# A mixture-of-experts layer in three phases: tokens scattered to expert lists in DRAM, tiles of one expert each, and a gather

## The chip, the core and the metric

One core of a Trainium2 chip runs the whole layer for 16 batches of 256 tokens of width 256. The metric is device microseconds of one execution, the median of several runs. The engines are TensorE (PE), VectorE (DVE), ScalarE (ACT), GpSimd (POOL) and SyncE (SP, which only issues DMAs here); each works through its own instructions in order, and they meet at semaphores.

## What is computed

The reference, cut to what matters (all float32):

```
x  = x + attention(layernorm(x), ctx)          # 16 heads of 16, 4 key groups, rope, masked softmax
u0 = layernorm(x)
u  = u0 + silu(pw @ depthwise_conv3(u0))       # the router's and the experts' input
logits = u @ router_w + router_b               # 8 experts
top_v, top_i = top_k(logits, 2);  top_w = softmax(top_v)
ye  = silu(einsum('bsd,eod->bseo', u, expert_w) + expert_b)      # every expert, 256 -> 256
moe = (sum over the two chosen experts of top_w * ye) @ out_w + out_b
h   = rmsnorm(u + moe, norm_w)
out = x + h + up(gelu(down(h)))                # 256 -> 64 -> 256
```

Only two of the eight `ye` of a token count, the others get weight zero.

## The kernel before

Tokens stand as 2 tiles of 128 partitions a batch. Matmuls that have to be near float32 are done as three (`mm3`): each operand is split into a float32r part `hi` (a copy on ScalarE) and the rest `lo` (a subtraction on VectorE or GpSimd), and hi*hi, hi*lo and lo*hi are summed in PSUM.

One software pipeline runs over the batches (`pipeline` calls each engine's `body(b, p)`, unrolled at both ends, a loop of two batches in the middle). Body b works on four batches at once: loads, layernorm, and the query and key projection of b+1 (flag `Fr`), attention of b (`A`), output projection, second layernorm, convolution and router of b-1 (`M1`), and experts, combination, and the feed-forward part of b-2 (`M2`, its last matmul in `M3`). The order of the parts on each engine is written out by hand in `body`. The parts that the change touches:

- Attention: `scores` (L1010) fills the two banks `sc` by chunks for `maxima` (L753); the negated maxima (`mx_t`, three bf16 terms) are transposed, copied to `mT` and sent by a DMA on SyncE's queue (L364) into rows of `q_stack`; then `scores_T` (L1027) fills the same banks for the exponentials (`exp_chunk`, L536), and `values` (L1042) multiplies by V. `scores` of the next batch waits for all exps of this one (`exp_ready`).
- Experts: `experts` multiplies the 2 token tiles by all 8 experts, in 8 chunks of 512 columns, each 6 matmuls and one for the bias, spread between the score chunks. ScalarE applies Silu (`ys_chunk`, L529), VectorE sums the weighted results (`combine`, L769), with a weight of zero for experts not chosen.
- After it: transposes of the sum, `moe_out`, the squares (L667), `ms` (L474) and `rstd` (L477) on GpSimd, `h` (L925), `down`, Gelu (L692), `up`, and the sum `y` (L848).

The heart of the expert part on TensorE:

```python
for k in range(NK):
    at = slice(ec * 512, (ec + 1) * 512)
    mm3(e_bank[e % 2], u_hi[:, p, k, q * P:(q + 1) * P], u_lo[:, p, k, q * P:(q + 1) * P],
        w_k(w_hi, "experts")[:, k, at], w_k(w_lo, "experts")[:, k, at], k == 0, False)
bias(e_bank[e % 2], B_EXPERTS + ec * 512, 512).then_inc(S["ex_mm"], 1)
```

Of the kernel before, what the change touches and what calls it, by code (L numbers as in the profile page):

```python
# [21 lines left out]
P = 128  # L22
# [14 lines left out]
ST_ROWS = MAX_ROW + 3  # L37
# [15 lines left out]
B_COLS = B_ROUTER + NE  # L53
BC_EXPERTS, BC_MOE_OUT, BC_UP, BC_ROUTER = 0, NE * D // P, NE * D // P + D // P, NE * D // P + 2 * D // P
BC_COLS = BC_ROUTER + 1
POOL_CONSTS = 11

WORK_COLS = 2 * NG * 2 * T + 2 * 2 * T + 9 * NT * D + 8 * D + T
CHUNKS = 8
Q_DMAS, K_DMAS = 2 * len(Q_TERMS) + 1, len(K_TERMS) + 1  # L60
# [15 lines left out]
def build(nc, a, out):  # L76
# [11 lines left out]
    with ctx:  # L88
# [3 lines left out]
        carved = [0]  # L92

        def carve(*dims):
            n = math.prod(dims)
            view = work[:, carved[0]:carved[0] + n]
            carved[0] += n
# [25 lines left out]
        pw_b = sb("pw_b", [P, NK])  # L123
# [42 lines left out]
        mx_r = sb("mx_r", [P, NT, NH])  # L166
        mx_t = sb("mx_t", [P, NT, P], BF16)
        mT = sb("mT", [3 * NH, T], BF16)
        probs = carve(2, NG, 2 * T)
        o_sb = carve(2, 2 * T)  # L170
        rec = sb("rec", [P, NT, NH])
        on = carve(NT, D)
# [13 lines left out]
        cv = carve(NK, T)  # L186
        cv_hi = sb("cv_hi", [P, NK, T], F32R)
        cv_lo = sb("cv_lo", [P, NK, T], F32R)
        sp_ = carve(NK, T)
        u = carve(NK, T)  # L190
        u_hi = sb("u_hi", [P, 2, NK, T], F32R)
        u_lo = sb("u_lo", [P, 2, NK, T], F32R)
        top_v = sb("top_v", [P, NT, 8])
        top_i = sb("top_i", [P, NT, 8], U32)
        top_f = sb("top_f", [P, NT, TOPK])
        top_d = sb("top_d", [P, NT])
        top_th = sb("top_th", [P, NT])
        top_w = sb("top_w", [P, TOPK, NT])
        hot = sb("hot", [P, NT, 2, NE])
        rw = sb("rw", [P, 2, NT, NE])  # L200
        ys = carve(4, 2, D)
        acc = carve(NT, D)
        sq = carve(NT, D)
# [3 lines left out]
        h = carve(NT, D)  # L207
        hx = carve(NT, D)
        hT_hi = sb("hT_hi", [P, NK, T], F32R)
        hT_lo = sb("hT_lo", [P, NK, T], F32R)  # L210
        cT_hi, cT_lo = hT_hi, hT_lo
        gl = carve(T)
        gl_hi = sb("gl_hi", [P, T], F32R)
        gl_lo = sb("gl_lo", [P, T], F32R)
        y = carve(NT, D)
# [13 lines left out]
            ln2_stats ln2_mv ln2_ve ln2_rstd ln2_neg ln2_shift xn2_ready x2T_mm z_ready tap_ready conv_step cv_hi_ready cv_lo_ready pw_mm sp_ready  # L229
            u_ready u_hi_ready u_lo_ready rt_mm topv_ready topi_ready topd_ready th_ready rw_step rw_ready  # L230
            ex_mm ys_ready comb_step cT_mm cT_hi_ready cT_lo_ready ow_mm sq_ready ms_ready rstd3_ready h_ready hx_ready
            hT_mm hT_hi_ready hT_lo_ready dn_mm gl_ready gl_hi_ready gl_lo_ready up_mm y_ready out_done dve_settled pool_settled""".split()
# [17 lines left out]
        def pipeline(eng, body):  # L250
# [9 lines left out]
            for b in (B - 2, B - 1, B, B + 1, B + 2):  # L260
                body(b, b % 2)
# [12 lines left out]
        up_late = w_late[:, W_AT["up"][0] - EARLY:W_AT["up"][1] - EARLY]  # L274
        block = ctx.enter_context(nc.Block())
# [3 lines left out]
        def _(sp):  # L279
# [27 lines left out]
            sp.dma_start(bias_c[0:NE, BC_ROUTER:BC_COLS], a["b_router"].rearrange("(p c) -> p c", p=NE)).then_inc(S["bias_in"], 16)  # L307
# [9 lines left out]
            sp.dma_start(pw_b, a["b_pw"]).then_inc(S["small_in"], 16)  # L317
# [7 lines left out]
            def bias_stack():  # L325
                sp.wait_ge(S["bias_step"], 4)
                for n in range(3):
                    for row, col, parts, cols in ((B_EXPERTS, BC_EXPERTS, P, NE * D // P), (B_MOE_OUT, BC_MOE_OUT, P, D // P),
                                                  (B_UP, BC_UP, P, D // P), (B_ROUTER, BC_ROUTER, NE, 1)):
                        sp.dma_start(bias_rows[n:n + 1, row:row + parts * cols],  # L330
                                     bias_t[n][0:parts, col:col + cols]).then_inc(S["bias_rows_in"], 16)

            def body(b, p):
# [3 lines left out]
                if live(b - 3):  # L337
                    wait(sp, "y_ready", b - 2)
                    sp.dma_start(out[b - 3], y).then_inc(S["out_done"], 16)
                if live(b + 1):  # L340
# [3 lines left out]
                    for term, ready in ((0, "t0_ready"), (1, "t1_ready")):  # L344
# [9 lines left out]
                        if term == 0:  # L354
# [3 lines left out]
                            sp.dma_start(k_stack[MASK_ROW:MASK_ROW + 1, o], mask_k).then_inc(S["k_stack_in"], 16)  # L358
                if live(b):
# [15 lines left out]
                if isinstance(b, int) and b == -1:  # L375
                    bias_stack()

            pipeline(sp, body)
            sp.wait_ge(S["out_done"], 16 * B)
# [3 lines left out]
        def _(pool):  # L383
# [25 lines left out]
            pool.wait_ge(S["id_ready"], 3)  # L409
# [15 lines left out]
            def body(b, p):  # L425
# [34 lines left out]
                if M1:  # L460
                    wait(pool, "sp_ready", 2 * m1 + 2)
                    wait(pool, "u_hi_ready", m1)
                    wait(pool, "u_lo_ready", m1)
                    g.tensor_tensor(u, z[:, :, 2:T + 2], sp_, ALU.add).then_inc(S["u_ready"], 1)  # L464
# [6 lines left out]
                if M2:  # L471
                    wait(pool, "sq_ready", 2 * m2 + 2)
                    settled(pool, "pool_settled")
                    g.tensor_scalar(ms3, ssum, 1.0 / D, RMS_EPS, ALU.mult, ALU.add).then_inc(S["ms_ready"], 1)  # L474
                    wait(pool, "ms_ready", m2 + 1)
                    wait(pool, "h_ready", 2 * m2)
# [830 lines left out]
```

## Time and profile before

| | |
|---|---|
| median of 3 runs | 842.2 us (841.02 to 843.84) |
| the profiled execution | 836.9 us |
| its span, first to last instruction | 835.1 us |
| TensorE busy (mean granted clock 0.93 of full) | 82% of the span |
| VectorE, ScalarE, GpSimd busy | 61%, 55%, 31% |
| DMA | 37.8 MB, mean 45 GB/s |

In the rows below, times are microseconds from the start of the span unless marked ns; "x8" is the number of instructions merged in a row, and what stands in brackets or behind the bar is the engine's idle time ahead of it and what ended that. PEclk is the granted clock of TensorE, 1.00 for 2.4 GHz and 0.50 for 1.2 GHz. A busy share is an average over stages with different limits. Waiting that delays nothing costs nothing, so what counts is what the last wait of a stage ends on.

### The profile page before, as it was taken

The numbers are of one execution on the slowest core, as the hardware profiler recorded it, in microseconds if no ns is written. First come the engines' busy times: TensorE is split into PE (matmuls) and PEld (weight loads), VectorE is DVE, ScalarE is ACT, GpSimd is POOL, SyncE is SP. The second block draws the span as 40 slices with busy tenths as digits, with TensorE's granted clock in tenths as the row PEclk, the third lists the DMA queues.
The fourth block names the chain that finished last, engine by engine and source line by source line (L and its number), as shares of the span: only waits on it lengthen the run. The fifth ranks groups of instructions, "written<-read, shape, count | busy, mean of one in ns | idle before, by whom it ended". The sixth has DMA issues, their size and how long they took to land.

```text
span 835.1 us, 13839 instructions
## 1 busy us (share of the span) xinstructions
PE 687.9 (82%) x4226; PEld 476.2 (57%) x4226; DVE 506.6 (61%) x1092; ACT 456.2 (55%) x727; POOL 258.8 (31%) x435
## 2 busy tenths in 40 slices
PE   3447589998979898999889798979889997978684
PEld 2312446574756575666657575656656574655553
DVE  5354738476767758574757576675847475653431
ACT  1314264756566565657565665656574656565432
POOL 4220232423325142414243241424152423212211
PEclk9558589999999999999999999999999999999886
DMA  6540313131221213131312212131313031000000
GB/s 180 122 95 18 53 35 53 35 56 45 39 63 31 43 42 52 33 65 34 63 36 44 55 32 49 36 48 46 53 33 65 9 54 22 27 2 13 0 13 13
DMA packets 49074, 37.76 MB, mean 45 GB/s; under 512 B 7856, under 2 KB 40016, under 8 KB 48912
## 3 DMA queue, kind: packets, MB, share of 16 engines
q1 hardware_dynamic: 48224, 36.95, 20.6%
q10 hardware_dynamic: 816, 0.39, 0.4%
q8 instruction: 17, 0.28, 0.1%
q14 instruction: 17, 0.14, 0.1%
HBM read 16.98 MB, written 4.21 MB: 25 GB/s over the span
## 4 chain that ended last, share of the span: by engine, by line
PE 45%; issue 15%; DVE 12%; POOL 11%; ACT 8%; DMA 5%; SPq 2%; ACTq 1%; POOLq 1%; DVEq 0%
PE e L975 8%; PE e L977 7%; PE e L976 7%; DVE mx L753 5%; DMA q_stack<-mT 4%; PE sc L1010 4%; PE e L980 4%; PE sc L1027 3%; PE g L1042 3%; DVE work L894 2%; ACT work L536 2%; POOL work L507 2%; POOL hot L498 2%; PE g L986 2%; PE e L1210 2%
## 5 line engine op out<-in xcount | busy, mean ns | idle before, releaser
L753 DVE TENSOR_REDUCE mx<-sc 128x4 f32<-128x1024 f32 x128 | 152.9, 1218 | 20.1 <-PE sc L1010 19.8
L529 ACT ACTIVATE work<-e 128x512 f32<-128x512 f32 x128 | 74.5, 594 | 109.5 <-PE e L980 109.5
L536 ACT ACTIVATE work<-sc 128x1024 f32<-128x1024 f32 x128 | 124.2, 1027 | 16.1 <-PE sc L1027 15.8
L975 PE MATMUL e<-w_hi,u_hi 128*128 128x512 f32 x256 | 113.2, 442 | 0.0
L1010 PE MATMUL sc<-k_stack,q_stack 97*128 97x256 bf16 x512 | 79.3, 285 | 35.8 <-DVE mx L753 35.7
L977 PE MATMUL e<-w_hi,u_lo 128*128 128x512 f32 x256 | 103.6, 405 | 0.0
L976 PE MATMUL e<-w_lo,u_hi 128*128 128x512 f32 x256 | 102.9, 402 | 0.0
L769 DVE SCALAR_TENSOR_TENSOR work<-work,rw 128x256 f32<-128x256 f32 x224 | 93.8, 482 | 12.1 <-ACT work L529 6.9
L1027 PE MATMUL sc<-q_stack,k_stack 100*128 100x512 bf16 x256 | 72.1, 396 | 31.9 <-DMA q_stack<-mT 20.8
L1010 PEld LDWEIGHTS sc<-k_stack,q_stack 97*128 97x128 bf16 x512 | 49.9, 102 | 56.9 <-DVE mx L753 43.2
L1042 PE MATMUL g<-work,v_aug 128*32 128x512 f32 x512 | 69.9, 618 | 2.9 <-ACT work L536 2.8
L745 DVE TENSOR_TENSOR hT_lo<-e,hT_hi 128x512 fp32r<-128x512 f32 x32 | 22.1, 692 | 81.8 <-ACT hT_hi L540 81.8
L980 PE MATMUL e<-bias_rows,ones_b 128*128 128x512 bf16 (+1 forms) x192 | 70.2, 365 | 0.0
L1027 PEld LDWEIGHTS sc<-q_stack,k_stack 100*128 100x128 bf16 x256 | 20.0, 99 | 80.1 <-ACT work L536 41.2
L459 POOL TENSOR_TENSOR cv_lo<-work,cv_hi 128x512 fp32r<-128x512 f32 x16 | 20.7, 1295 | 131.5 <-ACT cv_hi L540 131.5
L977 PEld LDWEIGHTS e<-w_hi,u_lo 128*128 128x128 f32 x256 | 49.3, 193 | 11.3
L976 PEld LDWEIGHTS e<-w_lo,u_hi 128*128 128x128 f32 x256 | 49.7, 194 | 6.3
L975 PEld LDWEIGHTS e<-w_hi,u_hi 128*128 128x128 f32 x256 | 49.3, 192 | 6.8
L925 DVE SCALAR_TENSOR_TENSOR work<-e,rstd,norm_w 128x256 f32<-128x256 f32 x32 | 14.0, 480 | 60.2 <-POOL rstd L477 60.2
L464 POOL TENSOR_TENSOR work<-z,work 128x512 f32<-128x512 f32 x16 | 21.7, 1355 | 84.7 <-ACT work L638 84.7
L540 ACT ACTIVATE onT_hi<-g 128x512 fp32r<-128x512 f32 x16 | 9.6, 598 | 59.2 <-PE g L986 59.2
L980 PEld LDWEIGHTS e<-bias_rows,ones_b 128*128 128x128 bf16 x192 | 19.0, 99 | 38.2 <-issue 36.6
(180 smaller groups left out, 1590.3 us busy)
## 6 DMA issues: line engine op xcount, KB each, us to landing
q_stack<-qk_t SPq DMA_DIRECT2D x186, 64.0 KB
xin<-in_x_tok SPq DMA_DIRECT2D x16, 256.0 KB, 3.0
ctxin<-in_ctx_T SPq DMA_DIRECT2D x16, 256.0 KB, 3.0
xres<-in_x_tok SPq DMA_DIRECT2D x16, 256.0 KB, 3.9
out_y<-work SPq DMA_DIRECT2D x16, 256.0 KB, 2.0
k_stack<-qk_t SPq DMA_DIRECT2D x96, 32.0 KB
work<-in_w_experts SPq DMA_DIRECT2D x1, 2048.0 KB, 9.5
rope_q<-in_rope_q SPq DMA_DIRECT2D x1, 512.0 KB, 4.5
```

What stands on the lines that cost most here:

```text
L529: s.activation(ys[:, e % 4].rearrange("p a d -> p (a d)"), e_bank[e % 2], ACT.Silu).then_inc(S["ys_ready"], 1)
L536: s.activation(probs[:, r % 2, 2 * (c % 2):2 * (c % 2) + 2].rearrange("p g n -> p (g n)"), sc[c % 2], ACT.Exp).then_inc(S["exp_ready"], 1)
L745: v.tensor_tensor(flat(dst), src, flat(hi).bitcast(F32), ALU.subtract).then_inc(S[done], 1)
L753: v.tensor_reduce(mx[:, q, R * g:R * g + R], sc[(c + 1) % 2].rearrange("p (r n) -> p r n", r=R), axis=AX.X, op=ALU.max).then_inc(S["max_re ...
L769: v.scalar_tensor_tensor(acc[:, q], src, weight, acc[:, q], ALU.mult, ALU.add).then_inc(S["comb_step"], 1)
L975: t.matmul(dst, l_hi, r_hi, start=start, stop=False)
L976: t.matmul(dst, l_hi, r_lo, start=False, stop=False)
L977: return t.matmul(dst, l_lo, r_hi, start=False, stop=stop)
L980: return t.matmul(dst, ones_b, bias_rows[:, at:at + n], start=False, stop=stop)
L1010: last = t.matmul(sc[(c + 1) % 2][:, r * T:(r + 1) * T], q_stack[0:S_ROWS, p, R * g + r, q * P:(q + 1) * P], k_stack[0:S_ROWS, p, g], star ...
L1027: last = t.matmul(sc[c % 2][:, i * 512:(i + 1) * 512], k_stack[0:ST_ROWS, p, g, kt * P:(kt + 1) * P], q_stack[0:ST_ROWS, p, R * g + 2 * ha ...
L1042: last = t.matmul(g_bank[half][32 * g:32 * g + 32], v_aug[:, p, kt, g], probs[:, r % 2, g], start=(kt == 0), stop=(kt == NT - 1))
```

## The change

The experts are no longer multiplied for all tokens. The kernel runs in three phases over all batches.

1. The old pipeline without experts and feed-forward part. `u` is made token by token (the convolution's pointwise matmul is turned round, its bias becomes a matmul), transposed for the router, and the router runs one body later (in `M2`). From the two chosen experts of each token a 0/1 matrix `picked` is made; a matmul with a strictly triangular matrix counts the tokens ahead of each in its expert's list, and a running base is added. GpSimd then scatters each tile of 128 rows twice, by four indirect DMAs a batch, into `x_rows` in DRAM, where each expert has a region. `u` and the attention's result `x1` go to DRAM too. The maxima keep two bf16 terms instead of three, and their copy into `q_stack` is issued by ScalarE.
2. VectorE works out from the lists' lengths which rows and which expert each of 72 tiles of 128 rows takes. SyncE loads a register for each tile and with it the tile's rows; TensorE loads registers with the expert's column in the weights. Two tiles make a pair: 8 transposes, a split into hi and lo, 14 matmuls, Silu, and a store to `y_rows` by GpSimd.
3. For each batch GpSimd gathers the four sets of 128 rows from `y_rows`; the two results of a token are weighted and summed, and the rest of the layer follows in a pipeline of three steps.

The diff, cut to what the text speaks of:

```diff
@@ SyncE, phase 1
-                if live(b - 3):
-                    wait(sp, "y_ready", b - 2)
-                    sp.dma_start(out[b - 3], y).then_inc(S["out_done"], 16)
+                if live(b - 2):
+                    wait(sp, "u_ready", b - 1)
+                    sp.dma_start(u_dram[b - 2], u_tok[:, p]).then_inc(S["u_out"], 16)
...
-                    wait(sp, "mT_ready", b + 1)
-                    sp.dma_start(q_stack[MAX_ROW:MAX_ROW + 3, p], mT).then_inc(S["m_rows_in"], 16)
...
@@ SyncE, phases 2 and 3
+            sp.wait_ge(S["tab_ready"], 1)
...
+            sp.wait_ge(S["rows_out"], 64 * B)
+            for i in range(PAIRS):
+                wait(sp, "tT_mm", i - SLOTS + 1)
+                for half in range(2):
+                    row = sp.value_load(rows_u[0:1, 2 * i + half:2 * i + half + 1], min_val=0, max_val=ROWS - P)
+                    sp.dma_start(xt[:, i % SLOTS, half], x_rows[bass.ds(row, P)]).then_inc(S[f"tile_in{i % SLOTS}"], 16)
+            for c in range(B):
+                if c + 2 < B:
+                    back(c + 2)
+                wait(sp, "y_ready", c + 1)
+                sp.dma_start(out[c], y[:, c % 2]).then_inc(S[f"out_done{c % 2}"], 16)
@@ GpSimd, phase 1
+                if M2:
+                    wait(pool, "pos_step", 4 * m2 + 4)
...
+                    for q in range(NT):
+                        for k in range(TOPK):
+                            g.indirect_dma_start(x_rows, bass.IndirectOffsetOnAxis(ap=idx_u[:, q * TOPK + k:q * TOPK + k + 1], axis=0),
+                                                 u_tok[:, p, q], None).then_inc(S["rows_out"], 16)
@@ GpSimd, phases 2 and 3
+            for i in range(PAIRS):
+                wait(pool, "yt_ready", i + 1)
+                g.dma_start(y_rows[2 * P * i:2 * P * (i + 1)].rearrange("(h p) d -> p h d", p=P),
+                            yt[:, i % SLOTS]).then_inc(S[f"tile_out{i % SLOTS}"], 16)
...
+            def gather(c):
+                wait(pool, "acc_ready", 2 * (c - 1))
+                for n in range(NT * TOPK):
+                    g.indirect_dma_start(yg[:, c % 2, n], None, y_rows, ...
+            gather(0)
+            gather(1)
+            for c in range(B):
+                wait(pool, "sq_ready", 2 * c + 2)
...
+                g.tensor_scalar(ms3, ssum, 1.0 / D, RMS_EPS, ALU.mult, ALU.add).then_inc(S["ms_ready"], 1)
...
+                g.tensor_tensor(rstd3, ms3, minus_half, ALU.pow).then_inc(S["rstd3_ready"], 1)
+                if c + 2 < B:
+                    gather(c + 2)
@@ ScalarE, phases 1 and 3
+                    s.dma_start(q_stack[MAX_ROW:MAX_ROW + MAX_TERMS, p], mT).then_inc(S["m_rows_in"], 16)
...
+            def first_half(c):
+                wait(act, f"yg_in{c % 2}", 64 * (c // 2 + 1))
+                wait(act, "acc_ready", 2 * (c - 1))
+                for q in range(NT):
+                    s.activation(first[:, c % 2, q], yg[:, c % 2, q * TOPK], ACT.Identity, bias=zero_c[:, 0:1],
+                                 scale=top_w[:, 0, NT * c + q:NT * c + q + 1]).then_inc(S["first_ready"], 1)
+            first_half(0)
+            for step in range(B + 1):
+                c, d = step, step - 1
+                if step + 1 < B:
+                    first_half(step + 1)
+                if c < B:
...
+                    copy(flat(cT_hi[c % 2]), bank(c, 0), "cT_hi_ready")
...
@@ TensorE, phase 2
+            turn(0)
+            for i in range(PAIRS):
+                cols = [pe.value_load(cols_u[0:1, 2 * i + half:2 * i + half + 1], min_val=0, max_val=(NE - 1) * D)
+                        for half in range(2)]
+                if i + 1 < PAIRS:
+                    turn(i + 1)
+                wait(pe, "xl_ready", i + 1)
+                wait(pe, "yt_ready", i - 1)
+                for half in range(2):
+                    to = e_bank[i % 2][:, half * D:(half + 1) * D]
+                    pick = bass.ds(cols[half], D)
+                    for k in range(NK):
+                        l_hi, l_lo = (x[i % 2][:, k, half * P:(half + 1) * P] for x in (xh, xl))
+                        mm3(to, l_hi, l_lo, w_k(w_hi, "experts")[:, k, pick], w_k(w_lo, "experts")[:, k, pick], k == 0, False)
+                    t.matmul(to, ones_b, bias_rows[:, pick], start=False, stop=True).then_inc(S["tl_mm"], 1)
```

## Rows read from the trace of the kernel before

**Rows 1.** The page, part 1: busy us of each engine, share of the span, instructions.

```profile
PE 687.9 (82%) x4226; PEld 476.2 (57%) x4226; DVE 506.6 (61%) x1092; ACT 456.2 (55%) x727; POOL 258.8 (31%) x435
```

**Rows 2.** The timeline of SyncE's queue: start, us, queue, line, copy.

```profile
57.77 0.80 SPq L364 DMA_DIRECT2D q_stack<-mT  x1
...
103.23 0.78 SPq L364 DMA_DIRECT2D q_stack<-mT  x1
...
421.62 0.79 SPq L364 DMA_DIRECT2D q_stack<-mT  x1
...
739.15 0.76 SPq L364 DMA_DIRECT2D q_stack<-mT  x1
```

**Rows 3.** Two stretches: length, busy us (instructions) of five engines, PEclk, DMA share, GB/s.

```profile
57.77:103.23 45.46, 27.18 (x137) 14.41 (x138) 24.09 (x38) 14.72 (x20) 6.02 (x7) 0.69 0.26 47
421.62:467.12 45.50, 40.43 (x267) 28.27 (x266) 30.59 (x69) 27.84 (x45) 15.81 (x26) 1.00 0.22 45
```

**Rows 4.** The timeline of one steady batch, ScalarE and VectorE.

```profile
425.13 1.94 ACT L536 ACTIVATE work<-sc 128x1024 f32<-128x1024 f32 x2 [0.37 <-PE sc L1027]
...
435.29 1.94 ACT L536 ACTIVATE work<-sc 128x1024 f32<-128x1024 f32 x2
...
445.05 1.21 DVE L753 TENSOR_REDUCE mx<-sc 128x4 f32<-128x1024 f32 x1
```

**Rows 5.** The timeline around the first copy to batch 1, ScalarE and VectorE.

```profile
53.46 0.38 ACT L540 ACTIVATE mT<-g 48x256 bf16<-48x256 bf16 x1 [5.79 <-PE g L1177]
...
76.03 4.41 DVE L956 TENSOR_TENSOR w_lo<-work,w_hi 128x4096 fp32r<-128x4096 f32 x1
```

**Rows 6.** Groups of instructions: busy us, mean ns of one, idle before and its releaser.

```profile
L769 DVE SCALAR_TENSOR_TENSOR work<-work,rw 128x256 f32<-128x256 f32 x224 | 93.8, 482 | 12.1 <-ACT work L529 6.9 <-ACT work L578 5.2
...
L529 ACT ACTIVATE work<-e 128x512 f32<-128x512 f32 x128 | 74.5, 594 | 109.5 <-PE e L980 109.5
...
L745 DVE TENSOR_TENSOR hT_lo<-e,hT_hi 128x512 fp32r<-128x512 f32 x32 | 22.1, 692 | 81.8 <-ACT hT_hi L540 81.8
...
L445 POOL TENSOR_TENSOR qk_r<-qk,qk_t 128x768 f32<-128x768 f32 x16 | 26.4, 1651 | 32.7 <-ACT qk_t L540 32.7
...
L600 ACT ACTIVATE xn<-x,shift,rstd 128x256 f32<-128x256 f32 x32 | 17.5, 594 | 29.1 <-POOL shift L455 29.1
```

**Rows 7.** The timeline of the tail, GpSimd and ScalarE.

```profile
782.76 1.18 POOL L464 TENSOR_TENSOR work<-z,work 128x512 f32<-128x512 f32 x1 [3.79 <-ACT work L638]
...
786.92 0.39 ACT L667 ACTIVATE work<-e 128x256 f32<-128x256 f32 x1 [2.32 <-PE e L980]
...
787.96 0.19 POOL L474 TENSOR_SCALAR ms<-ssum 128x2 f32<-128x2 f32 x1 [4.02 <-ACT work L667]
...
788.23 0.70 POOL L477 TENSOR_TENSOR rstd<-ms,minus_half 128x2 f32<-128x2 f32 x1
...
822.05 0.72 POOL L477 TENSOR_TENSOR rstd<-ms,minus_half 128x2 f32<-128x2 f32 x1
```

**Rows 8.** The timeline of TensorE in the first whole batch and in a steady one.

```profile
83.09 1.12 PE L986 MATMUL g<-ident,work 128*128 128x128 f32 x4 [4.26 <-DVE work L836]
...
87.06 0.41 PE L975 MATMUL g<-w_hi,onT_hi 128*128 128x256 f32 x1
87.27 0.41 PE L976 MATMUL g<-w_lo,onT_hi 128*128 128x256 f32 x1
...
449.03 0.28 PE L977 MATMUL g<-w_hi,onT_lo 128*128 128x256 f32 x1
449.15 0.28 PE L975 MATMUL g<-w_hi,onT_hi 128*128 128x256 f32 x1
```

**Rows 9.** DMA issues (KB each, us to landing), and one on SyncE's timeline.

```profile
xin<-in_x_tok SPq DMA_DIRECT2D x16, 256.0 KB, 3.0
...
work<-in_w_experts SPq DMA_DIRECT2D x1, 2048.0 KB, 9.5
...
383.85 0.35 SPq L283 DMA_DIRECT2D xin<-in_x_tok  x1
```

More of the change, by code:

```diff
@@ L204, in build @@
+        yg = at(0, 2, NT * TOPK, D)
+        acc = at(2048, 2, NT, D)
+        first = at(3072, 2, NT, D)
+        res = at(4096, 2, NT, D)
+        h = at(5120, 2, NT, D)
+        hx = at(6144, 2, NT, D)
+        sq = at(7168, NT, D)
+        u_back = at(7680, 2, NT, D)
+        x1_back = at(8704, 2, NT, D)
+        y = at(9728, 2, NT, D)
+        gl = at(10752, 2, T)
         ssum = sb("ssum", [P, NT])
@@ new lines, in _, with tile_hi @@
+            act.preload_act_table(ACT.Silu)
+            act.wait_ge(S["base_cast"], 1)
+            for e in range(1, NE, 2):
+                row = act.value_load(base_u[0:1, e:e + 1], min_val=0, max_val=NE * REGION - P)
+                s.dma_start(x_rows[bass.ds(row, P)], zeros).then_inc(S["zero_out"], 16)
+            act.wait_ge(S["topd_ready"], B)
+            s.activation(top_th, top_d.rearrange("p b q -> p (b q)"), ACT.Tanh, scale=0.5).then_inc(S["th_ready"], 1)
+            def tile_hi(i):
+                wait(act, "tT_mm", i + 1)
+                wait(act, "tl_mm", 2 * (i - 1))
+                copy(flat(xh[i % 2]), g_bank[i % 2], "xh_ready")
@@ L909, in body @@
[L909 to L917 removed]
+                    link(v.tensor_scalar(mx_t[:, :, 0:NH], mx, -1.0, None, ALU.mult), "m_step", b + 1)
@@ new lines, in _, with sum_up @@
+            for i in range(PAIRS):
+                wait(dve, "xh_ready", i + 1)
+                wait(dve, "tl_mm", 2 * (i - 1))
+                v.tensor_tensor(flat(xl[i % 2]), g_bank[i % 2], flat(xh[i % 2]).bitcast(F32),
+                                ALU.subtract).then_inc(S["xl_ready"], 1)
+                if i == 2:
+                    gather_table()
+            def sum_up(c):
+                wait(dve, "cT_mm", c - 1)
+                for q in range(NT):
+                    wait(dve, "first_ready", 2 * c + q + 1)
+                    v.scalar_tensor_tensor(acc[:, c % 2, q], yg[:, c % 2, q * TOPK + 1],
+                                           top_w[:, 1, NT * c + q:NT * c + q + 1], first[:, c % 2, q], ALU.mult,
+                                           ALU.add).then_inc(S["acc_ready"], 1)
@@ L1193, in body @@
                     scores_T(b, p, 0)
[L1194 to L1198 removed]
                     scores_T(b, p, 1)
                     values(b, p, 0)
+                    scores_T(b, p, 2)
                 if M2:
[L1202 to L1213 removed]
@@ L1214, in body @@
[L1214 to L1227 removed]
+                    wait(pe, "pick_ready", m2 + 1)
@@ new lines, in body @@
+                    wait(pe, "topi_ready", 2 * m2 + 2)
+                    ranks = [e_bank[1][:, RANK_AT + n * NE:RANK_AT + (n + 1) * NE] for n in range(NT + 1)]
+                    t.matmul(ranks[0], before_b, picked[:, 0], start=True, stop=True)
+                    t.matmul(ranks[1], before_b, picked[:, 1], start=True, stop=False)
+                    t.matmul(ranks[1], ones_b, picked[:, 0], start=False, stop=True)
+                    t.matmul(ranks[2], ones_b, picked[:, 0], start=True, stop=False)
@@ L1228, in body @@
+                    t.matmul(ranks[2], ones_b, picked[:, 1], start=False, stop=True).then_inc(S["rk_mm"], 1)
                 if A:
@@ L1249, in _, with turn @@
-            pipeline(pe, body)
+            pipeline(pe, body)
+            def turn(i):
+                wait(pe, f"tile_in{i % SLOTS}", 32 * (i // SLOTS + 1))
+                wait(pe, "xl_ready", i - 1)
+                for k in range(NK):
+                    for half in range(2):
+                        last = t.transpose(g_bank[i % 2][:, (2 * k + half) * P:(2 * k + half + 1) * P],
+                                           xt[:, i % SLOTS, half, k * P:(k + 1) * P], ident)
+                last.then_inc(S["tT_mm"], 1)
```

697 lines of the change are left out of this document (368 added, 329 removed).

## The prediction

> **What bounds the kernel now.** I read the page first: TensorE is busy 82% of the span, VectorE 61%, ScalarE 55%, GpSimd 31% [rows 1]. That makes TensorE look like the bound, and the change takes most of its expert work away. So the next question is whether a batch without expert work was shorter. SyncE's queue marks the batches: each issues one copy `q_stack<-mT` (L364) between the two halves of the attention, and from 421.62 to 739.15 seven batches take 317.5 us, 45.4 each [rows 2]. The first whole batch, from 57.77 to 103.23, has no expert, combine, or FFN work (the loop reaches those two batches later), and yet takes 45.5 [rows 2]. The table by stretches shows why: in it TensorE is busy 27.2 us, at a granted clock of 0.69, against 40.4 us at 1.00 in a steady batch; no other engine is over 24.1 [rows 3]. What sets that batch is a chain from engine to engine. Inside a steady batch the exps run from 425.13 to 437.23 (12.1 us), then come 7.8 us to the first maximum at 445.05, and some 22 us of maxima and work put between them until the next copy [rows 4]. The reader is to see that the maxima of batch b+1 wait for the exps of batch b (both use `sc`), so a batch is a serial loop over VectorE, ScalarE and one DMA round trip, and the expert matmuls have largely filled its gaps.
>
> **The change part by part.** I build the span of the new kernel as a sum.
>
> *Phase 1, start.* Before, the copy of batch 0 goes out at 57.77 although ScalarE's copy `mT` starts at 53.46 and takes 0.38 [rows 5], because it stands in SyncE's queue behind other `q_stack` copies; it now goes out from ScalarE. Some more constants on GpSimd cost under 1 us at the front. I take 54.5. From there to batch 1, 45.5 as before: the new body does the same work in it, also the 4.41 us split of the expert weights on VectorE [rows 5].
>
> *Phase 1, period.* One bound is the batch without experts: 45.5 minus that split, which VectorE works through ahead of `rk` and all that follows, 41.1; the new router and rank steps add little. The other is the steady batch with what leaves the chain: eight exps, two of which take 1.94, would need about 8.9 with their gaps instead of 12.1 (3.2 saved), the output sum `y` and matmuls ahead of `rk` (1.3), in the maxima six of the fourteen 0.48 us combines and waits behind expert matmuls (about 4.7), against a new 0.69 for `u_lo` [rows 4, 6]: 45.4 - 8.5 = 36.9. They differ mainly in TensorE's clock: the first ran much of its time at the lower level. The new phase has the same gaps between its bursts of matmuls as that batch, so I take 39.5, nearer to it. 14 periods: 553.
>
> The four scatters of a batch are on GpSimd, behind the positions, and finish before its next `qk` add is late as long as one costs under 2 us; I cost them at nothing, with that cover. The added stores of `u` and `x1` wait in SyncE's queue for data that is done; nothing critical stands behind them now that `mT` has left it.
>
> *Tail of phase 1.* Before, `u` of the last batch is done at 783.94, 44.8 after its copy [rows 2, 7]. Without the experts of the batch before it in between, about 42. Then its transposes, router, maxima, ranks and positions, about 7.5, and 17 small chained VectorE instructions for the tables with a register load and the first tile, 8.5 (estimates, at 0.2 to 0.7 for each and 0.1 for a hand-over). Together 58.
>
> *Phase 2.* 36 pairs of tiles. TensorE does 8 transposes and 14 matmuls of 256 columns a pair. A 256-column matmul follows the next after 0.12 at full and 0.21 at half clock; four transposes take 1.12 at half [rows 8]. So 2.8 us at full, 5.2 at half. ScalarE (two of 0.59) and VectorE (0.69) are less [rows 6]. TensorE also loads two registers from SBUF ahead of its matmuls, and SyncE two for its loads. No row shows such a load: it is bounded by nothing and by the 3.0 in which 256 KB get from DRAM to SBUF [rows 9]. I take 0.9, nearer to nothing, since it moves four bytes. 2.8 + 1.8 + 0.4 for hand-overs is 5.0 a pair; 36 pairs and 6 for filling: 186. Ends: 2.8 and 8.8 a pair, so 107 and 323. The 512 KB of a pair need about 2.5 us at the rate of the expert load (2 MB in 9.5) [rows 9], hidden behind the 5.0; without that cover a load is late by its 3.0.
>
> *Phase 3.* Here the order of the instructions decides. On GpSimd `gather(c + 2)` stands behind `rstd3` of batch c. On ScalarE `first_half(c + 2)`, which waits for all four gathers, stands ahead of `cT_hi(c + 1)`. And `rstd3` of c+1 needs that copy. So each step holds a whole gather in its loop, although it is meant to be two batches ahead. The loop: four gathers on GpSimd, their landing, two scaled copies 1.1, `cT_hi` 0.60 (an activation of the shape of L529), `cT_lo` 0.69, 14 matmuls 3.2 with drain (at 0.21, the pace that TensorE showed after the wait of 4.26 at 83.09), `res` 0.69, from the squares to `ms` 1.04, `ms` and `rstd3` 0.97, five hand-overs of 0.1: 8.8 [rows 6 to 8] plus gathers and landing. No row shows an indirect DMA on GpSimd. From below, a plain issue on SyncE takes 0.35 [rows 9]; from above, GpSimd's longest steady instruction takes 1.65 [rows 6]. I take 1.2, nearer to GpSimd's own instructions, since it has 128 row numbers to work through. Landing after issue: the 3.0 of a 256 KB load less its issue, for half the bytes, about 2.0. A step is 4.8 + 2.0 + 8.8 = 15.6; 15 steps: 234. With both ends 1.4 + 2.0 + 7.2 (full clock) = 10.6 and 6.6 + 2.0 + 8.8 = 17.4.
>
> The Trainium skill (DMA: Bandwidth & Descriptors, section on the anatomy of one DMA on the gpsimd path) counts the making of descriptors as small and puts most of a fixed 2.0 us on the write's receipt. By that the four gathers would cost GpSimd hardly more than SyncE's 0.35 each, a step would be an estimated 12.2 at half clock and the sum 51 less. No row tells it from the 1.2, so it stays with the lower end.
>
> The way in: last store (0.6 + 1.2 + 2.0), eight gathers (two batches) and landing 11.6, the rest of the first loop 8.8: 24. The way out, from the end of `rstd3` to the end of the span, was 12.3 before [rows 7].
>
> *Sum:* 54.5 + 45.5 + 553 + 58 + 186 + 24 + 234 + 12.3 = 1167.3 of span, with 1.8 around it 1169. The profiled execution of before (836.9) is 0.6% under the median of the runs shown (842.2); with that 1175.
>
> **The rivals.**
> *The attention keeps its period.* The chain of phase 1 holds against the lost work and stays at 45.4: 83 more, 1260. For it speaks the 45.5 of the batch without experts; against it, 4.4 of that are the weight split.
> *Phases 2 and 3 run at the pace of their busiest engine.* The gathers land ahead and register loads cost nothing: TensorE 2.8 a pair, VectorE 5.8 a step (five at 0.69, four at 0.48, `gl_lo` 0.45): 107 + 87 for 186 + 234, about 950. Against it speaks the order on ScalarE.
> *Everything runs at the pace of its busiest engine* (the other side). One mechanism: the waits overlap in all phases, as in-order queues with two buffers would if no chain closed on itself. Phase 1 is then VectorE's 30.6 a batch [rows 3] less the combines and FFN parts, about 23: 14 x 23 = 322, in all 717. It decides from a period of 31.9 in phase 1, with the two other phases also at their engines' pace. Against it speak the shared `sc` banks and the first batch, where VectorE was busy 24.1 of 45.5 [rows 3].
> *GpSimd's indirect DMAs are dear.* At 3.0 each, nearly twice its longest instruction, a step is 22.8 (+108), the way in 14 longer, the tail 7, and in phase 1 twelve microseconds of scatters push `qk`, its two terms, and with them `xn2` back by about 4 a batch (+56): about 1360. It decides from about 2. No row of GpSimd speaks for or against it.
> The Trainium skill (GPSIMD Engine Reference, section on performance pitfalls for Q7 kernels) warns that a read command for each index costs about 102 cycles that don't overlap. If scatter and gather were made so, 128 indices at its 1.2 GHz would be an estimated 10.9 us each, both outer phases would hang on GpSimd, and the time would be an estimated 2,100. No row here shows such a cost; of the chance of dear gathers I give it a sixth.
>
> **How the numbers follow.** My forecast 0.72, period unchanged 0.05, later phases at engine pace 0.07, all at engine pace 0.04, dear gathers 0.12. The time is that of the likeliest, 1175. Its own bounds: period 36.9 to 41.1 (-36, +22), pairs (-79, +137), steps (-75, +27); not all at one end, so some 1040 to 1300. To leave out no more than 2 in 10, the range goes up to the dear gathers: 1040 to 1360; out stay 950, 717 and the far half of the dear gathers. Faster by over 0.3% comes only from all at engine pace, 0.03, with 0.01 for a time within 0.3% (about what a measurement of this kernel can tell from no change); slower 0.96.
>
> **What would show it.** Phase 1: a period of `q_stack<-mT` near 39.5, with the expert matmuls gone and TensorE's clock well under 1.00. Phase 2: tile matmuls 5 us a pair apart, TensorE idle ahead of them with nothing the profile names. Phase 3: ScalarE's `first` waiting on the gathers in every step, 15 us apart, and GpSimd busy with indirect DMAs for 1.2 each. I am wrong if the gathers are there before `first` asks (steps under 10 us), if phase 1 falls under 32, or if an indirect DMA costs over 2 us.

## The result, and the profile of the changed kernel

| | before | after |
|---|---|---|
| median of the runs | 841.6 us | 1090.3 us |
| profiled execution: time, span | 836.9, 835.1 us | 1088.5, 1086.7 us |
| last batch's copy `q_stack<-mT` | 739.2 | 650.2 |

The changed kernel takes 1.297 times as long (95% interval 1.289 to 1.305). The last row of the table says where: the last of these copies goes out 89.0 us earlier, and what then follows takes 436.5 us instead of 95.9. The forecast was 1175, with a range of 1040 to 1360.

The page, part 1, of the changed kernel (columns as in [rows 1]), and two of its slice rows, each digit a fortieth of the span:

```profile
PE 676.0 (62%) x4026; PEld 477.0 (44%) x4026; DVE 495.3 (46%) x1076; ACT 407.0 (37%) x626; POOL 346.9 (32%) x478
...
PE   2575777686777777687677666367772443344336
...
PEclk9576787797697698688778678579997567776667
```

Against [rows 1] TensorE's busy time fell by 12 us only: the clock granted on the mean is 0.76 instead of 0.93, and at the lower level a matmul counts for longer (0.41 us against 0.28 for one of 256 columns). No engine is busy for much over 60% now, and in the last quarter TensorE stands mostly at 3 or 4 tenths.

The same copy as in [rows 2], now on ScalarE's queue (timeline; batches 0, 1 and 15):

```profile
53.92 0.68 ACTq L727 DMA_DIRECT2D q_stack<-mT  x1
...
100.89 0.66 ACTq L727 DMA_DIRECT2D q_stack<-mT  x1
...
650.18 0.62 ACTq L727 DMA_DIRECT2D q_stack<-mT  x1
```

From 100.89 to 650.18 are 14 periods of 39.24. A steady batch by its window (columns as in [rows 3]), and in it the exps and the first maximum (timeline, as in [rows 4]):

```profile
414.97:454.93 39.96, 30.07 (x177) 19.74 (x176) 22.50 (x54) 18.27 (x25) 14.62 (x20) 0.76 0.34 71
```

```profile
419.42 3.77 ACT L646 ACTIVATE work<-sc 128x1024 f32<-128x1024 f32 x4
423.67 4.01 ACT L646 ACTIVATE work<-sc 128x1024 f32<-128x1024 f32 x4 [0.48 <-PE sc L1209]
...
434.67 1.21 DVE L870 TENSOR_REDUCE mx<-sc 128x4 f32<-128x1024 f32 x1
```

The exps now take 8.3 us from first to last, 12.1 before, and from the last exp to the first maximum there are 7.0 us instead of 7.8; but from the copy to the first exp there are 4.4 instead of 3.5. TensorE is busy for 10.4 us less than in [rows 3], is granted 0.76 of its clock instead of 1.00, and the batch is shorter by 5.5.

The middle phase, TensorE's timeline of one pair of tiles (the four transposes of the next pair in one row, then 14 matmuls):

```profile
757.42 0.63 PE L1365 MATMUL g<-ident,work 128*128 128x128 f32 x4 [0.69 <-issue]
757.80 0.37 PE L1157 MATMUL e<-w_hi,xT_hi 128*128 x1
...
759.43 0.28 PE L1384 MATMUL e<-bias_rows,ones_b 128*128 x1
...
760.41 0.63 PE L1365 MATMUL g<-ident,work 128*128 128x128 f32 x4 [0.69 <-issue]
```

The next pair begins 2.99 us later. In each there is a gap of 0.69 in which TensorE waits for nothing that the row names: there the two register loads stand in the program. The view of their line has them on TensorE's sequencer, which is not counted as busy (duration in ns, smallest, median and largest, then first and last start):

```profile
L1372 PEldq TENSOR_LOAD <-cols_u x72: 295/306/785, 711.7 to 821.4; - x72
```

The last phase, one step from `rstd3` to `rstd3` (timeline; GpSimd's, ScalarE's and VectorE's rows on its path):

```profile
956.94 0.72 POOL L626 TENSOR_TENSOR rstd<-ms,minus_half 128x2 f32<-128x2 f32 x1
...
957.85 1.03 POOL L614 DMA_INDIRECT work<-y_rows,y_idx  x1 [0.19 <-issue]
...
961.72 0.95 POOL L614 DMA_INDIRECT work<-y_rows,y_idx  x1 [0.31 <-issue]
964.51 1.09 ACT L780 ACTIVATE work<-work,zero_c,top_w 128x256 f32<-128x256 f32 x2 [7.12 <-DMA work<-y_rows,y_idx]
965.50 0.57 ACT L650 ACTIVATE xT_hi<-g 128x512 fp32r<-128x512 f32 x1
...
966.11 0.69 DVE L862 TENSOR_TENSOR xT_lo<-g,xT_hi 128x512 fp32r<-128x512 f32 x1 [6.15 <-ACT xT_hi L650]
...
970.30 0.69 DVE L1119 TENSOR_TENSOR work<-g,work 128x512 f32<-128x512 f32 x1 [2.90 <-PE g L1162]
...
971.02 0.42 ACT L803 ACTIVATE work<-work 128x256 f32<-128x256 f32 x1 [4.46 <-DVE work L1119]
...
972.02 0.19 POOL L623 TENSOR_SCALAR ms<-ssum 128x2 f32<-128x2 f32 x1 [9.36 <-ACT work L803]
972.30 0.71 POOL L626 TENSOR_TENSOR rstd<-ms,minus_half 128x2 f32<-128x2 f32 x1
```

The reader is to see one closed loop. `rstd3` ends at 957.66; four gathers keep GpSimd until 962.67 (5.0 us); their data are there at 964.51 (1.8 us), for which ScalarE has waited 7.12; from there it is 7.8 to the next `rstd3`. The page's groups sum it up (busy us, mean ns; idle before and its releaser):

```profile
L598 POOL DMA_INDIRECT x_rows<-work,idx_u x64 | 63.7, 996 | 25.6 <-issue 25.6
L614 POOL DMA_INDIRECT work<-y_rows,y_idx x64 | 62.9, 983 | 20.4 <-issue 17.4
...
L780 ACT ACTIVATE work<-work,zero_c,top_w 128x256 f32<-128x256 f32 x32 | 17.4, 592 | 117.0 <-DMA work<-y_rows,y_idx 117.0
```

The first line is the scatter, the second the gather: about 0.99 us of GpSimd each and some 0.30 between two. ScalarE's first scaled copy waited 117 us in all for gathers that the program meant to be two batches ahead.

### The profile page after: what moved, and what is told of

Same layout as the page of the kernel before. It is cut to its first block and busy times, and to the rows that moved or that the text cites. A ratio compares the mean times of both kernels' runs of the same rounds, so it can differ in the third digit from the quotient of the medians.

```text
span 1086.7 us, 14256 instructions
## 1 busy us (share of the span) xinstructions
PE 676.0 (62%) x4026; PEld 477.0 (44%) x4026; DVE 495.3 (46%) x1076; ACT 407.0 (37%) x626; POOL 346.9 (32%) x478
## 5 line engine op out<-in xcount | busy, mean ns | idle before, releaser
L1192 PE MATMUL sc<-k_stack,q_stack 97*128 97x256 bf16 x512 | 107.0, 364 | 35.3 <-DVE mx L870 35.2
L1209 PE MATMUL sc<-q_stack,k_stack 99*128 99x512 bf16 x256 | 76.1, 402 | 23.3 <-ACT work L646 21.3
L598 POOL DMA_INDIRECT x_rows<-work,idx_u x64 | 63.7, 996 | 25.6 <-issue 25.6
L614 POOL DMA_INDIRECT work<-y_rows,y_idx x64 | 62.9, 983 | 20.4 <-issue 17.4
L605 POOL DMA_DIRECT2D y_rows<-work x36 | 25.8, 717 | 94.4 <-ACT work L771 90.5
L1168 PE MATMUL g<-ident,xn 128*128 128x128 f32 x128 | 29.2, 369 | 36.2 <-ACT xn L701 32.7
L572 POOL TENSOR_TENSOR work<-xn,work 128x512 f32<-128x512 f32 x16 | 20.2, 1262 | 98.4 <-ACT work L731 98.4
L1365 PE MATMUL g<-ident,work 128*128 128x128 f32 x144 | 23.5, 287 | 39.3 <-issue 24.9
L1157 PE MATMUL g<-w_hi,onT_hi 128*128 128x256 f32 x64 | 21.7, 339 | 36.2 <-DVE onT_lo L862 36.2
L650 ACT ACTIVATE xT_hi<-g 128x512 fp32r<-128x512 f32 x42 | 24.9, 593 | 49.4 <-PE g L1168 28.5
```

The source lines that it names most:

```text
L598: g.indirect_dma_start(x_rows, bass.IndirectOffsetOnAxis(ap=idx_u[:, q * TOPK + k:q * TOPK + k + 1], axis=0), u_tok[:, p, q], None).then_i ...
L605: g.dma_start(y_rows[2 * P * i:2 * P * (i + 1)].rearrange("(h p) d -> p h d", p=P), yt[:, i % SLOTS]).then_inc(S[f"tile_out{i % SLOTS}"], 16)
L614: g.indirect_dma_start(yg[:, c % 2, n], None, y_rows, bass.IndirectOffsetOnAxis(ap=y_idx[:, NT * TOPK * c + n:NT * TOPK * c + n + 1], axis ...
L650: s.activation(dst, src, ACT.Copy).then_inc(S[done], 1)
L1157: t.matmul(dst, l_hi, r_hi, start=start, stop=False)
L1168: last = t.transpose(dst[:, k * T + q * P:k * T + (q + 1) * P], src[:, q, k * P:(k + 1) * P], ident)
```

## The experiments

Times are medians; the ratio is to the kernel before on the same chip, with its 95% interval. The changed kernel itself stands at 1090.3. The runs come from several chips, on which the kernel before took 836.7 to 841.6, so a difference between two rows of some 5 us says little by itself; the periods and steps read from the traces carry the argument.

| run | us | ratio |
|---|---|---|
| gather first | 988.0 | 1.181 (1.179 to 1.184) |
| gather twice | 1167.5 | 1.393 (1.387 to 1.400) |
| gather first, twice | 1040.8 | 1.242 (1.236 to 1.248) |
| fixed columns | 1070.4 | 1.278 (1.275 to 1.281) |
| fixed columns and rows | 1061.6 | 1.267 (1.261 to 1.272) |
| copy back on SyncE | 1096.8 | 1.306 (1.300 to 1.311) |
| scatter twice | 1123.3 | 1.336 (1.330 to 1.341) |
| before, few expert matmuls | 806.6 | 0.958 (0.954 to 0.963) |
| before, copy from ScalarE | 836.2 | 0.996 (0.993 to 0.999) |
| before, that and two terms | 827.7 | 0.988 (0.984 to 0.991) |

**The gather ahead of the mean square.**

```diff
             for c in range(B):
+                if c + 2 < B:
+                    gather(c + 2)
                 wait(pool, "sq_ready", 2 * c + 2)
...
                 g.tensor_tensor(rstd3, ms3, minus_half, ALU.pow).then_inc(S["rstd3_ready"], 1)
-                if c + 2 < B:
-                    gather(c + 2)
```

> GpSimd issues the gather of batch c+2 ahead of its mean square of batch c instead of behind its rstd3. Theory (the order of the instructions holds a whole gather, 5.0 us of issue and 3.5 us to its landing, in every step's loop): the gathers are a step ahead, ScalarE no longer waits for them, a step falls from 15.6 to 7.6 to 8.8 us (the one step of the changed kernel that has no gather before it took 7.6), 14 steps times 7.3 are 102 us: about 988 us, 975 to 1000. Rival (GpSimd's own pace and the landing hold the step, wherever the gather stands, since the mean square then waits behind the gathers): steps of 12 us or more, 1040 to 1090 us.

988.0. The waits of GpSimd and ScalarE in the last phase with this order, from 860 to 950 (us in total, times, longest):

```profile
ACT work L803 <- DVE work L1119: 35.7, 11, 3.9
POOL ms L625 <- ACT work L803: 24.8, 11, 3.1
...
ACT work L780 <- DMA work<-y_rows,y_idx: 0.6, 1, 0.6
```

```profile
849.65 0.72 POOL L628 TENSOR_TENSOR rstd<-ms,minus_half 128x2 f32<-128x2 f32 x1
...
974.17 0.69 POOL L628 TENSOR_TENSOR rstd<-ms,minus_half 128x2 f32<-128x2 f32 x1
```

15 steps in 124.5 us are 8.3 each; the wait for gathers is gone. No instruction was removed: two lines in another place are worth 102 us.

**The gather twice, in either order.** The second one goes into the room of the expert weights, which nobody reads any more.

```diff
-                    g.indirect_dma_start(yg[:, c % 2, n], None, y_rows,
+                    for to in (yg, spare):
+                        g.indirect_dma_start(to[:, c % 2, n], None, y_rows,
...
-                wait(act, f"yg_in{c % 2}", 64 * (c // 2 + 1))
+                wait(act, f"yg_in{c % 2}", 128 * (c // 2 + 1))
```

> The changed kernel, each of the gathers of the last phase issued twice, the second into a buffer that nobody reads. Theory (every gather stands whole in the loop of a step): four more of 1.28 us each (0.98 and a gap of 0.30) make a step 15.6 + 5.1 = 20.7 us, 14 steps 72 us and the two batches of the way in some 10 more: about 1172 us, 1160 to 1185. Rival (what ScalarE waits for is the landing of the data, not GpSimd's issue): half of that or less, 1100 to 1130 us.

> The same doubling with the gather ahead of the mean square. Theory (a step is now the longer of the chain, 8.3 us, and of GpSimd's own work): GpSimd has 8 times 1.28, the mean square and rstd3, 11.4 us in a step, 14 steps of 11.4 instead of 8.3 are 43 us over the 988 and some 10 for the way in: about 1040 us, 1025 to 1050. Rival (the gathers stay hidden): 1000 us, of which the way in is 10. Rival (they add in full as in the other order): 1070 us.

1167.5 and 1040.8. In the change's own order two `rstd3` stand 20.40 apart:

```profile
939.85 0.71 POOL L628 TENSOR_TENSOR rstd<-ms,minus_half 128x2 f32<-128x2 f32 x1
940.75 1.04 POOL L616 DMA_INDIRECT work<-y_rows,y_idx  x1 [0.19 <-issue]
942.10 0.97 POOL L616 DMA_INDIRECT w_hi<-y_rows,y_idx  x1 [0.30 <-issue]
...
960.25 0.72 POOL L628 TENSOR_TENSOR rstd<-ms,minus_half 128x2 f32<-128x2 f32 x1
```

With the gather first, 11.5, and GpSimd has no wait left ahead of `ms`:

```profile
928.87 0.72 POOL L630 TENSOR_TENSOR rstd<-ms,minus_half 128x2 f32<-128x2 f32 x1
...
938.93 1.12 POOL L616 DMA_INDIRECT w_hi<-y_rows,y_idx  x1 [0.30 <-issue]
940.12 0.19 POOL L627 TENSOR_SCALAR ms<-ssum 128x2 f32<-128x2 f32 x1
940.40 0.71 POOL L630 TENSOR_TENSOR rstd<-ms,minus_half 128x2 f32<-128x2 f32 x1
```

So in one order a gather adds to the chain in full (4.9 us more a step on the mean for four more of 1.28), in the other it costs nothing until GpSimd's own work is longer than the chain.

**Fixed columns, and fixed rows.** The expert of a tile is its number times 8 over 72, not what the router chose; in the second kernel every tile is also loaded from the first rows of its list.

```diff
-                cols = [pe.value_load(cols_u[0:1, 2 * i + half:2 * i + half + 1], min_val=0, max_val=(NE - 1) * D)
-                        for half in range(2)]
+                cols = [(2 * i + half) * NE // TILES * D for half in range(2)]
...
-                    row = sp.value_load(rows_u[0:1, 2 * i + half:2 * i + half + 1], min_val=0, max_val=ROWS - P)
+                    row = (2 * i + half) * NE // TILES * REGION
```

> TensorE takes the weights of each tile from a column fixed in advance, without the two register loads of a pair; the experts of the tiles are then not those that the router chose. Theory (the 0.7 us per pair in which TensorE waits for nothing are its register loads, and it is the bound of the middle phase): a pair falls from 3.05 to 2.35 us, 36 times 0.7 are 25 us: about 1065 us. Rival 1 (SyncE with its two register loads and issues of 1.37 us each a pair is next): a pair of 2.75 us, about 1079 us. Rival 2 (the tiles' transfers set the pair): no change, 1090 us.

> As the kernel with fixed columns, and SyncE also loads its tiles from rows fixed in advance (the first tile of a list each time), without register loads. Theory (TensorE's register loads were the bound): the same as with fixed columns alone, within 4 us, about 1065 us. Rival 1 (SyncE's issues were next): it falls further, to a pair of 2.3 us only here, about 1063 against 1079 us. Rival 2 (transfers): 1090 us still.

1070.4 and 1061.6. The stores of the 36 pairs (duration of the issue, then first and last start), in the changed kernel, with fixed columns, and with both:

```profile
L605 POOL DMA_DIRECT2D y_rows<-work x36: 712/714/794, 719.0 to 825.1; - x36
```

```profile
L605 POOL DMA_DIRECT2D y_rows<-work x36: 712/714/794, 723.9 to 808.9; - x36
```

```profile
L605 POOL DMA_DIRECT2D y_rows<-work x36: 712/714/794, 720.8 to 795.7; - x36
```

35 intervals each: 3.03, 2.43 and 2.14 us a pair. TensorE's gap in the same stretch, 740 to 800, in the changed kernel and with fixed columns:

```profile
PE g L1365 <- issue: 15.0, 19, 1.0
```

```profile
PE g L1365 <- DMA work<-x_rows: 4.9, 4, 2.3
```

The nameless wait, 0.79 us each time, is gone with the register loads, so it was theirs: some 0.4 a load. Only 0.60 a pair is gained, because now and then a tile comes late in its place. With fixed rows that goes too, and TensorE is busy without a gap (50.0 of the 50 us from 735 on). The expectation for the second kernel, within 4 us of the first, was missed: it is 8.8 us below it. Whether SyncE's register loads made the tiles late or rows that had not been read before, the two times don't tell apart, since the second kernel changes both. The traces lean to the register loads: with fixed columns SyncE's issues are never closer than 1.1 us, two of which are more than TensorE's 2.14 for a pair, and with fixed rows two come 0.37 apart; from issue to landing a tile takes 2.5 us at the median with the one and 2.4 with the other.

**The copy back on SyncE.**

```diff
-                    s.dma_start(q_stack[MAX_ROW:MAX_ROW + MAX_TERMS, p], mT).then_inc(S["m_rows_in"], 16)
...
                     sp.dma_start(xres, a["x_tok"][b]).then_inc(S["xres_in"], 16)
+                    wait(sp, "mT_ready", b + 1)
+                    sp.dma_start(q_stack[MAX_ROW:MAX_ROW + MAX_TERMS, p], mT).then_inc(S["m_rows_in"], 16)
```

> The copy of the row maxima's terms into q_stack goes back from ScalarE's queue to SyncE's, behind the load of xres, as in the kernel before; all else as changed. Theory (with the expert work gone the period of phase 1 is the chain of maxima and exps; where the copy is issued from is worth little): the first copy goes out some 3 us later, the period of 39.2 us grows by less than 0.5, 1090 to 1101 us. Rival (it was the move of the copy that took 3 us or more out of each batch): a period of 42 us or more, about 1130 to 1140 us.

1096.8. Only the first copy is late, by 8 us against its data; later ones are not:

```profile
53.40 0.37 ACT L652 ACTIVATE mT<-g 32x256 bf16<-32x256 bf16 x1 [5.45 <-PE g L1317]
61.68 0.67 SPq L430 DMA_DIRECT2D q_stack<-mT  x1
...
107.77 0.68 SPq L430 DMA_DIRECT2D q_stack<-mT  x1
...
656.80 0.66 SPq L430 DMA_DIRECT2D q_stack<-mT  x1
```

14 periods of 39.22: the move has no part in the shorter period.

**Every scatter twice.** The second goes into a list that nobody reads, and the waits count twice as many.

```diff
-                            g.indirect_dma_start(x_rows, bass.IndirectOffsetOnAxis(ap=idx_u[:, q * TOPK + k:q * TOPK + k + 1], axis=0),
+                            for rows in (x_rows, x_rows2):
+                                g.indirect_dma_start(rows, bass.IndirectOffsetOnAxis(ap=idx_u[:, q * TOPK + k:q * TOPK + k + 1], axis=0),
```

> Each of the four scatters of a batch is issued twice, the second time into a list that nobody reads. Theory (the scatters are hidden in phase 1: GpSimd has done them before anything waits for it): the period of 39.2 us stays within 0.4 us although GpSimd has 4 times 1.3 = 5.2 us more in each batch; only the tail behind the last batch grows by 5 to 8 us, 1095 to 1104 us. Rival (GpSimd's scatters stand in the loop of phase 1): the period grows by 3 to 5 us, 1140 to 1170 us.

1123.3, between the two, and a miss for the theory on both counts. ScalarE's `mT` of batches 1 and 15 are at 101.29 and 671.29, so the period is 40.7, 1.5 more for 5.1 us of GpSimd, which makes 21 us. From `mT` of batch 15 to the first tile's load there are 71.9 us instead of 58.7, 13 more where 5 to 8 were expected. The last scatter of a batch and the second add behind it, here and in the changed kernel:

```profile
409.67 0.96 POOL L600 DMA_INDIRECT x_rows<-work,idx_u  x1 [0.30 <-issue]
...
411.55 1.28 POOL L549 TENSOR_TENSOR qk<-rq 128x512 f32<-128x512 f32 x1
```

```profile
432.35 0.96 POOL L598 DMA_INDIRECT x_rows<-work,idx_u  x1 [0.30 <-issue]
...
434.91 1.26 POOL L548 TENSOR_TENSOR qk<-rq 128x512 f32<-128x512 f32 x1 [0.84 <-DVE rq L914]
```

With four scatters GpSimd is ready 0.84 us before VectorE's `rq`; with eight it doesn't wait. In a steady batch the scatters are hidden, but with little to spare; behind the last batch they are not.

The chain of work that ended last shows it in the changed kernel (start, us, what; cut to the end of the tail):

```profile
704.64 3.02 DMA x_rows<-work,idx_u
707.74 0.27 SPq L467
```

VectorE has the tables ready at 706.10. SyncE waits on for the last scatter, issued at 704.64 and landed 3.02 us later (the zero rows behind the lists had landed 0.3 us before it), and only then loads the register for the first tile.

**Before, with two of seven expert matmuls.** The output lacks the products left out.

```diff
-                for k in range(NK):
-                    at = slice(ec * 512, (ec + 1) * 512)
-                    mm3(e_bank[e % 2], u_hi[:, p, k, q * P:(q + 1) * P], u_lo[:, p, k, q * P:(q + 1) * P],
-                        w_k(w_hi, "experts")[:, k, at], w_k(w_lo, "experts")[:, k, at], k == 0, False)
+                at = slice(ec * 512, (ec + 1) * 512)
+                t.matmul(e_bank[e % 2], u_hi[:, p, 0, q * P:(q + 1) * P], w_k(w_hi, "experts")[:, 0, at],
+                         start=True, stop=False)
```

> The kernel before, with two of the seven matmuls of each expert chunk (the first product and the bias), so that five sevenths of the expert matmuls, about the share that the change saves, are left out where they stood and the output lacks those products; all other instructions and waits stay. 40 matmuls of 512 columns less in a batch are 9 to 10 us of TensorE. Theory (a batch is a chain over VectorE, ScalarE and a DMA round trip, and the expert matmuls fill its gaps): the period falls from 45.4 by 2 to 4 us only, 780 to 810 us. Rival 1 (TensorE was the bound): by all of 9 to 10 us, 690 to 710 us. Rival 2 (the lower clock that comes with an idler TensorE takes it all back): 835 to 850 us.

806.6. A steady batch (columns as in [rows 3]):

```profile
453.56:497.46 43.90, 35.51 (x225) 23.64 (x225) 30.31 (x68) 27.50 (x45) 15.45 (x26) 0.89 0.22 47
```

40 matmuls less, TensorE's busy time 4.9 us less, while its clock goes from 1.00 to 0.89, and the batch 1.6 shorter than in [rows 3]. By the timelines of batches 3 to 13 the stretch from the first maximum to the last got 2.9 us shorter, and that from the copy to the first exp 1.0 longer, at a granted clock of 0.50 to 0.78 where it was 0.94 to 1.00: so the second rival, by which the lower clock takes the gain back, holds for a third of it. So a cut of the expert matmuls to about the share of the change, were it free, would gain the kernel before 35 us. ScalarE's and VectorE's part of the expert work stays in this run. The phases that make the cut possible add 340 us behind the attention.

**Two parts of the change alone, in the kernel before.** First the copy from ScalarE, then also two terms of the row maxima.

```diff
-                    wait(sp, "mT_ready", b + 1)
-                    sp.dma_start(q_stack[MAX_ROW:MAX_ROW + 3, p], mT).then_inc(S["m_rows_in"], 16)
...
+                    wait(act, "q_stack_in", 16 * Q_DMAS * (b + 1))
+                    wait(act, "mT_ready", b + 1)
+                    s.dma_start(q_stack[MAX_ROW:MAX_ROW + 3, p], mT).then_inc(S["m_rows_in"], 16)
```

```diff
-                    link(v.scalar_tensor_tensor(mx_r, mx, -1.0, mx_t[:, :, 0:NH], ALU.mult, ALU.subtract),
-                         "m_step", 3 * b + 2)
-                    link(v.tensor_copy(mx_t[:, :, NH:2 * NH], mx_r), "m_step", 3 * b + 3)
-                    v.tensor_tensor(mx_t[:, :, 2 * NH:3 * NH], mx_r, mx_t[:, :, NH:2 * NH],
-                                    ALU.subtract).then_inc(S["m_ready"], 1)
+                    v.scalar_tensor_tensor(mx_t[:, :, NH:2 * NH], mx, -1.0, mx_t[:, :, 0:NH], ALU.mult,
+                                           ALU.subtract).then_inc(S["m_ready"], 1)
```

> The kernel before with one part of the change alone: the copy of the row maxima's terms is issued from ScalarE and no longer waits in SyncE's queue. Theory (in a steady batch the copy went out 0.4 us after its data, and only the first was late, by 4.3 us): 1 to 5 us less, 836 to 840 of 841. Rival (a few tenths of a batch each time too): 8 us or more less, 833 or less.

> The kernel before with that and with two terms of the row maxima instead of three, as in the change. The two VectorE instructions less stand in the chain of a batch between the last maximum and the copy. Theory (the chain sets the batch): 0.3 to 0.8 us less a batch, 5 to 12 us, with the copy from ScalarE 826 to 836 us. Rival (other work covers them): no more than with the copy alone, 836 to 840 us.

836.2 and 827.7, against 839.0 for the kernel before beside them. The last one beats both kernels (ratio 0.988, 0.984 to 0.991). That is 8.4 us in 16 batches, 0.5 a batch. By the timelines of batches 3 to 13 half of it lies between the last maximum and `mT` (0.3), where two chained VectorE instructions of 0.2 us went, and the other half between the copy and the first exp (0.3); the copy is smaller by a third, too, and no run tells its part from that of the instructions.

## Why the prediction was right, and which term was off

The sum, term by term, in the order of the prediction; the measured values add up to the span:

| term | forecast | measured | from, to |
|---|---|---|---|
| start | 54.5 | 53.9 | copy of batch 0 |
| batch 0 to 1 | 45.5 | 47.0 | copies, 53.92 to 100.89 |
| 14 periods | 553 | 549.3 | to 650.18 |
| tail | 58 | 58.3 | to the first tile's load, 708.45 |
| middle phase | 186 | 116.7 | to the last store, 825.13 |
| way in | 24 | 23.7 | to the end of the first `rstd3`, 848.81 |
| 15 steps | 234 | 225.8 | to the end of the last, 1074.57 |
| way out | 12.3 | 12.1 | to the end of the span |

*The reading of the kernel before* was right: a batch is a chain, not TensorE. The run with few expert matmuls shows it, and the period without experts came out at 39.24 for 39.5. How the 6.2 us that it fell by divide between the parts of the change is only partly shown: the cut of expert matmuls is worth 1.8 (ScalarE's `mT` of batches 3 and 15 at 192.27 and 715.54 make it 43.6, against 45.4), the two terms 0.5, the move of the copy nothing. The remaining 3.9 are, by the argument, the exps, the combines and the FFN's share together; no run separates them. Where in the batch it lies the timelines do show (means of batches 3 to 13): the exps 3.8 less (3.2 forecast), from the last exp to the first maximum 0.9 less (1.3 forecast), from the first maximum to the last 2.2 less (4.0 forecast, 4.7 less the 0.69 of `u_lo`), from there to `mT` 0.4 less and from the copy to the first exp 1.2 more (neither in the sum). The 39.5 was picked between two bounds and not added up, so that it fits within 0.3 is in part luck.

*The step of the last phase* was right by its order: gathers 5.0 for 4.8, landing 1.8 for 2.0, the rest (964.51 to the end of `rstd3` at 973.01) 8.5 for 8.8. The 1.2 for a gather was a pick between 0.35 and 1.65 with no row of its own; that it came so near was luck. Turning the order is the proof of the loop, with 102 us. The last step holds no gather and took 7.6, which I had counted as a full one: the 8 us between 234 and 225.8.

The Trainium skill (DMA: Bandwidth & Descriptors, the gpsimd path in the anatomy of one DMA) counts the making of descriptors as small, by which a step was to be an estimated 12.2. This trace has 0.98 us of GpSimd for each gather and a step of 15.6, so the issue of an indirect DMA was not small here; how much of it is the making of descriptors, no run shows. The warning of the Trainium skill (GPSIMD Engine Reference, performance pitfalls for Q7 kernels), by which 128 indices would be an estimated 10.9 us, does not bear on these instructions: they took 0.98.

*The tail* came out by misses that cancel. `u` of the last batch was done 39.8 after its copy (42 forecast), the positions 9.6 later (7.5), the first tile's load 8.8 later (8.5). This last part was to be VectorE's tables; what ended it was the landing of the last scatter, and the forecast had the scatters at nothing. Its limit for them in a steady batch, 2 us each, was too wide as well: with a slack of 0.84 us for four it is about 1.5, an estimate.

*The middle phase* is the term that was mis-sized, 5.0 us a pair against 3.03, and with 69 us most of the 81 by which the span was missed. All three of its parts were too large. I counted eight transposes in a pair, as the text on the change does, but the page has 144 in 36 pairs, so four; without the other four the 2.8 would have been 2.24, and with both fixed it is 2.14. The register loads, put at 1.8 a pair, are 0.8. The 0.4 for hand-overs is not there, since TensorE begins the next pair's transposes ahead of this pair's products. The place of the wait, and that no wait in the profile names it, were as told. SyncE's loads don't set the pair: from 740 to 800 SyncE waits 13.5 us for TensorE. Without TensorE's register loads it waits 3.4, and its tiles begin to come late.

*The rivals.* That the attention keeps its period, and that everything runs at engine pace, fell with 39.24. Of the rival with the later phases at engine pace, the middle phase came part of the way (3.03 against TensorE's 2.24), the last one did not: 15.6 a step, and 8.3 with its order turned, against 5.8 of VectorE. Dear indirect DMAs: at 0.98 they are not; the doubled scatter and gather show the price at twice that, 33 and 77 us.

## What to carry to other kernels

Before work is taken off the busiest engine, look for a stretch of the trace without that work: if it is as long, the engine was filling a chain's gaps, and its work was nearly free where it stood. Work that is moved out of a full pipeline into a phase of its own loses its cover and pays its latency (here 340 us behind the attention, for 89 gained ahead of it). A prefetch is only as early as the instruction ahead of it on its queue: two batches ahead in its index, it was still inside the loop because it was issued behind that loop's last instruction.

## What the runs showed of the hardware

- An indirect DMA of 128 rows of 1 KB keeps GpSimd 0.98 us as a gather and 1.00 as a scatter, with 0.30 before the next. I had found no row for it and taken 1.2.
- A register load from SBUF costs TensorE some 0.4 us (0.79 for the two of a pair). It shows in no busy column, only as idle time with the releaser "issue" and, by its line, as a TENSOR_LOAD of 0.31 us at the median on TensorE's sequencer.
- TensorE's clock followed the order of the program. In a step of the changed kernel TensorE waits 6.9 us for `xT_lo`; the matmuls behind that go 0.21 apart until 969.9, at a granted clock of 0.50, and then 0.12 apart (0.95 from 969.9 to 972.3), the paces of the lower and the higher level (1.2 and 2.4 GHz). The last phase was granted 0.70 on the mean with the gather in the loop, and 0.81 with the gather first:

```profile
863.60:1066.24 202.64, 86.83 (x467) 76.47 (x465) 67.96 (x129) 48.66 (x130) 62.80 (x78) 0.70 0.24 81
```

```profile
848.00:960.00 112.00, 78.47 (x464) 66.98 (x464) 70.10 (x134) 51.41 (x137) 63.83 (x80) 0.81 0.44 144
```

Nearly the same number of matmuls kept TensorE busy for 86.8 us in the one and 78.5 in the other.
